# Group averages of a normalization on VectorE, offset products 512 columns wide, statistics of the first image by halves

**Trace summary.** The page is one execution under the profiler, slowest core; times in us unless marked ns, Lnnn a source line. Parts: engine busy times, 40 slices in busy tenths (PEclk is TensorE's granted clock), DMA queues, the critical chain, the costliest instruction groups (busy, mean ns, idle before and its releaser), DMA issues.

```text
span 1988.3 us, 29129 instructions
## 1 busy us (share of the span) xinstructions
PE 1977.9 (99%) x10016; PEld 1694.6 (85%) x10016; DVE 1621.5 (82%) x2261; ACT 1003.9 (50%) x1522; POOL 309.3 (16%) x328
## 2 busy tenths in 40 slices
PE   8999999999999999999999999999999999999999
PEld 7888888888888888888888888888888888888887
DVE  7797887978879688796987979788797887969868
ACT  6464454644545455454644546445464454545542
POOL 2030210302102020020201203021020210202001
PEclk8999999999999999999999999999999999999999
DMA  5423425244152431525233342341524315252232
GB/s 201 181 106 118 145 77 198 81 142 158 32 200 84 176 121 53 180 85 200 95 105 131 102 179 100 126 148 58 200 79 155 146 32 200 85 192 104 73 119 75
DMA packets 74203, 250.60 MB, mean 126 GB/s; under 512 B 13184, under 2 KB 14208, under 8 KB 65984
## 3 DMA queue, kind: packets, MB, share of 16 engines
q1 hardware_dynamic: 73488, 248.40, 35.3%
q0 software_dynamic: 688, 1.85, 0.3%
HBM read 209.20 MB, written 40.96 MB: 126 GB/s over the span
## 4 chain that ended last, share of the span: by engine, by line
PE 97%; DMA 1%; DVE 1%; SPq 0%; ACT 0%; POOL 0%; issue 0%; ACTq 0%
PE ps L374 32%; PE ps L375 32%; PE ps L376 32%; DMA pv_lo<-pv_keep 1%; DMA xs_b<-in_x 0%; PE ps L435 0%; DVE bn L259 0%; DMA pv_keep<-tot 0%; SPq L409 0%; ACT xs_a L321 0%; PE ps L287 0%; PE ps L267 0%; ACT xs_b L321 0%; DVE res L340 0%; DVE xs_a L342 0%
## 5 line engine op out<-in xcount | busy, mean ns | idle before, releaser
L374 PE MATMUL ps<-pt_hi,v_hi 128*128 128x512 f32 x1024 | 398.5, 389 | 0.0
L375 PE MATMUL ps<-pt_lo,v_hi 128*128 128x512 f32 x1024 | 398.5, 389 | 0.0
L376 PE MATMUL ps<-pt_hi,v_lo 128*128 128x512 f32 x1024 | 398.3, 389 | 0.0
L374 PE MATMUL ps<-g_hi,h_hi 128*128 128x512 f32 x896 | 348.5, 389 | 0.0
L375 PE MATMUL ps<-g_lo,h_hi 128*128 128x512 f32 x896 | 348.5, 389 | 0.0
L376 PE MATMUL ps<-g_hi,h_lo 128*128 128x512 f32 x896 | 348.5, 389 | 0.0
L374 PE MATMUL ps<-pv_hi,h_hi 128*128 128x256 f32 x896 | 256.1, 286 | 0.1
L375 PE MATMUL ps<-pv_lo,h_hi 128*128 128x256 f32 x896 | 253.6, 283 | 0.0
L376 PE MATMUL ps<-pv_hi,h_lo 128*128 128x256 f32 x896 | 253.5, 283 | 0.0
L1248 POOL PARTITION_ALL_REDUCE tot<-acc x32 | 70.3, 2198 | 1146.1 <-DVE acc L1044 1146.1
L376 PEld LDWEIGHTS ps<-pt_hi,v_lo 128*128 128x128 f32 x1024 | 192.3, 188 | 40.0
(11 more groups left out here) (141 smaller groups left out, 3405.7 us busy)
## 6 DMA issues: line engine op xcount, KB each, us to landing
res<-in_x SPq DMA_DIRECT2D x31, 1024.0 KB, 5.2
pv_hi<-pv_keep SPq DMA_DIRECT2D x16, 1792.0 KB, 7.3
pv_lo<-pv_keep SPq DMA_DIRECT2D x16, 1792.0 KB, 11.2
wm_hi<-wm_keep SPq DMA_DIRECT2D x15, 1792.0 KB, 7.3
wm_lo<-wm_keep SPq DMA_DIRECT2D x15, 1792.0 KB, 11.2
xs_b<-in_x SPq DMA_DIRECT2D x17, 1024.0 KB, 5.0
xs_a<-in_x SPq DMA_DIRECT2D x16, 1024.0 KB, 4.8
ob<-in_x SPq DMA_DIRECT2D x15, 1024.0 KB, 6.9
```

The costliest lines, as they stand in the source:

```text
L374: nc.tensor.matmul(ps[:, bank, cs], lh, rh, start=first, stop=False, skip_group_check=seeded)
L375: nc.tensor.matmul(ps[:, bank, cs], lh, rl, start=False, stop=False, skip_group_check=seeded)
L376: return nc.tensor.matmul(ps[:, bank, cs], ll, rh, start=False, stop=last, skip_group_check=seeded)
```

**Starting point.**

| what | before |
|---|---|
| time of the kernel, median of 3 | 1987.64 us |
| the profiled execution, its own time | 1990.04 us |
| its span in the trace | 1988.3 us |
| TensorE matmul busy | 1977.9 us, 99% |
| VectorE busy | 1621.5 us, 82% |
| ScalarE busy | 1003.9 us, 50% |
| GpSimd busy | 309.3 us, 16% |
| mean granted TensorE clock | 0.997 |
| the chain that ended last, TensorE's part | 97% |
| idle time of TensorE that ended with another engine's work | 6.4 us in 3 waits, all in the setup |

**Computes.**

```python
h = _group_norm(x, w, b)            # mean and variance over 16 channels x 1024 pixels
qkv = jnp.einsum('bchw,oc->bohw', h, qkv_w) + qkv_b[None, :, None, None]
q, k, v = jnp.split(qkv, 3, axis=1)   # each then (B, N, C)
attn = jax.nn.softmax(jnp.einsum('bnc,bmc->bnm', q, k) * scale, axis=-1)
h = jnp.einsum('bnm,bmc->bnc', attn, v)
h = jnp.einsum('bchw,oc->bohw', h, proj_w) + proj_b[None, :, None, None]
return x + h
```

**Change tried.** The averages over a group's 16 channels are made on VectorE: the four columns of channel sums stand in a 128 x 32 tile, which is transposed in blocks of 32 x 32, summed over runs of 16, scaled, spread back over the 16 and transposed again. The matmuls with gavg, their bank and their waits are gone. In the loop all 14 VectorE steps of it stand together behind the last low half of the first column half, GpSimd's coefficients move behind its first sum over the partitions, and ScalarE's normalization moves behind the exponentials of the second column half. In the setup the statistics start when the first half of the image has landed, and each of the two bias products becomes 12 matmuls with 512 columns, of the already split weights by a broadcast bias column; the resulting row (the same in all partitions) is copied by ScalarE, multiplied by a unit matrix on VectorE and summed, which leaves one value for each partition.

```diff
-        gavg = sb("gavg", [P, P])
+        ident = sb("ident", [P, P])
+        chan, chan_t, group_t, group = (sb(n, [P, SQ]) for n in ("chan", "chan_t", "group_t", "group"))
+        group_v, gsum = sb("group_v", [P, SQ]), sb("gsum", [P, SQ // GS])
+        gmean, vhalf = group[:, 0:CT], group_v[:, 0:CT]
...
-                dve.wait_ge(x_in, 32)
+                dve.wait_ge(x0a_in, 16)
+            if first and part == CT:
+                dve.wait_ge(x0b_in, 16)
...
-        def channel_means(dve, b):
-            dve.wait_ge(stat, at(b, STATS, 2 * CT))
-            nc.vector.reduce_sum(msum[:, :], bn4[:, :, :, 1], AX_X).then_inc(stat, 1)
-
-        def group_mean_mm(pe, b, bank):
-            pe.wait_ge(stat, at(b, STATS, 2 * CT + 1))
-            nc.tensor.matmul(ps[:, bank, 0:CT], gavg[:, :], msum[:, :], start=True, stop=True).then_inc(grp_mm, 1)
-
-        def group_deviation(dve, b, bank):
-            k = 2 * CT + 1
-            dve.wait_ge(grp_mm, at(b, 2, 1))
-            nc.vector.tensor_copy(gmean[:, :], ps[:, bank, 0:CT]).then_inc(stat, 1)
+        def over_groups(dve, b, k, out, scale, offset):
+
+            dve.wait_ge(stat, at(b, STATS, k))
+            nc.vector.transpose(chan_t[:, :], chan[:, :]).then_inc(stat, 1)
             dve.wait_ge(stat, at(b, STATS, k + 1))
+            nc.vector.reduce_sum(gsum[:, :], chan_t[:, :].rearrange("p (g s) -> p g s", s=GS), AX_X).then_inc(stat, 1)
+            dve.wait_ge(stat, at(b, STATS, k + 2))
+            nc.vector.tensor_scalar(group_t[:, :].rearrange("p (g s) -> p g s", s=GS),
+                                    gsum[:, :].unsqueeze(2).broadcast_to([P, SQ // GS, GS]),
+                                    scale, offset, ALU.mult, ALU.add).then_inc(stat, 1)
+            dve.wait_ge(stat, at(b, STATS, k + 3))
+            nc.vector.transpose(out[:, :], group_t[:, :]).then_inc(stat, 1)
+
+        def group_stats(dve, b):
+
+            k = 2 * CT
+            if isinstance(b, int) and b == 0:
+                dve.wait_ge(consts, 2)
+            dve.wait_ge(stat, at(b, STATS, k))
+            nc.vector.reduce_sum(chan[:, 0:CT], bn4[:, :, :, 1], AX_X).then_inc(stat, 1)
+            over_groups(dve, b, k + 1, group, 1.0 / (GS * SUBS), 0.0)
+            k += 5
+            dve.wait_ge(stat, at(b, STATS, k))
             nc.vector.tensor_tensor(dmean[:, :, :], bn4[:, :, :, 1],
...
-        def group_var_mm(pe, b, bank):
-            pe.wait_ge(stat, at(b, STATS, 2 * CT + 6))
-            nc.tensor.matmul(ps[:, bank, 0:CT], gavg[:, :], vsum[:, :], start=True, stop=True).then_inc(grp_mm, 1)
-
-        def rsqrt_seed(dve, b, bank):
-            dve.wait_ge(grp_mm, at(b, 2, 2))
-            nc.vector.tensor_scalar(vhalf[:, :], ps[:, bank, 0:CT], EPS, 0.5, ALU.add, ALU.mult).then_inc(stat, 1)
...
+            over_groups(dve, b, k + 4, group_v, 0.5 / (GS * SUBS), 0.5 * EPS)
...
         def output_offset(dve):
-            dve.wait_ge(vec_mm, 2)
-            nc.vector.tensor_tensor(obias[:, :], ps[:, O_BANK, 0:CT], bp[:, :], ALU.add).then_inc(vec_out, 1)
+            row_to_columns(dve, 1, obias)
+            dve.wait_ge(small_in, 4 * 16)
+            nc.vector.tensor_tensor(obias[:, :], obias[:, :], bp[:, :], ALU.add).then_inc(vec_out, 1)
+            dve.wait_ge(vec_out, 6)
+
+        def scores_offset(dve):
+            row_to_columns(dve, 0, gbias)
+            nc.vector.tensor_tensor(tbias[:, :], gbias[:, 2:4], gbias[:, 0:2], ALU.subtract).then_inc(vec_out, 1)
...
-        def vector_product(pe, w, vec, bank, js):
-
-            for j in js:
-                for t in range(CT):
-                    mm = nc.tensor.matmul(ps[:, bank, j:j + 1], w[:, 1, t, j * P:(j + 1) * P],
-                                          vec[:, t:t + 1], start=(t == 0), stop=(t == CT - 1))
-            if CT - 1 in js:
-                mm.then_inc(vec_mm, 1)
+        def offset_product(pe, pair, first, bank):
+
+            for t in range(CT):
+                left = [v[:, first + t:first + t + 1].broadcast_to([P, P]) for v in (bqkv_hi, bqkv_lo)]
+                mm = product(bank, left, (WS_HI[pair][:, 1, t, :], WS_LO[pair][:, 1, t, :]), t == 0, t == CT - 1)
+            mm.then_inc(vec_mm, 1)
+
+        def row_to_columns(dve, k, out):
+
+            dve.wait_ge(vec_ev, k + 1)
+            dve.wait_ge(consts, 5)
+            row, diag = (st[:, k, i, :].rearrange("p (j c) -> p j c", c=P) for i in range(2))
+            nc.vector.tensor_tensor(diag, row, ident[:, :].unsqueeze(1).broadcast_to([P, CT, P]),
+                                    ALU.mult).then_inc(vec_out, 1)
+            dve.wait_ge(vec_out, 3 * k + 1)
+            nc.vector.reduce_sum(out[:, :], diag, AX_X).then_inc(vec_out, 1)
+            dve.wait_ge(vec_out, 3 * k + 2)
...
-            sp.dma_start(xs_a[:, :, :], xv[0, :, 0:2, :]).then_inc(x_in, 16)
-            sp.dma_start(xs_b[:, :, :], xv[0, :, 2:4, :]).then_inc(x_in, 16)
+            sp.dma_start(xs_a[:, :, :], xv[0, :, 0:2, :]).then_inc(x0a_in, 16)
+            sp.dma_start(xs_b[:, :, :], xv[0, :, 2:4, :]).then_inc(x0b_in, 16)
...
         def pe_setup(pe):
             weight_product(pe, 0)
-            pe.wait_ge(small_in, 4 * 16)
-            vector_product(pe, raw0, bq, U_BANK, (0, 1))
-            pe.wait_ge(consts, 4)
-            group_mean_mm(pe, 0, NORM_BANK)
-            vector_product(pe, raw0, bq, U_BANK, (2, 3))
-            group_var_mm(pe, 0, NORM_BANK)
+            pe.wait_ge(bqkv_lod, 1)
+            offset_product(pe, 0, 0, U_BANK)
             weight_product(pe, 1)
             pe.wait_ge(wm_lod, 7)
+
+        def offset_row(act, k, bank):
+            act.wait_ge(vec_mm, k + 1)
+            nc.scalar.activation(st[:, k, 0, :], ps[:, bank, :], ACT.Copy).then_inc(vec_ev, 1)
...
                     weight_hi(act, 1, 3)
+                    offset_row(act, 0, U_BANK)
...
+                if p == P6:
+                    offset_row(act, 1, O_BANK)
...
+            group_stats(dve, 0)
...
             h_lo_half(dve, 0, P6)
+            scores_offset(dve)
             output_offset(dve)
             h_lo_half(dve, 0, P4)
...
                     pe.wait_ge(pv_raw, 1)
-                    vector_product(pe, raw1, bv, O_BANK, (0, 1))
-                if first and (s, p) == (0, P5):
-                    vector_product(pe, raw1, bv, O_BANK, (2, 3))
...
                 for i, p in V_ORDER:
-                    if nxt is not None and (i, p) == (0, P5):
-                        pe.wait_ge(v_out7, at(b, 4, 2 * r + 2))
-                        if r == 0:
-                            group_mean_mm(pe, nxt, STAT_BANK)
-                        else:
-                            group_var_mm(pe, nxt, STAT_BANK)
                     v_product(r, i, p)
             outputs(0)
...
             exponentials(1, 1)
-            if nxt is not None:
-                for j in range(CT):
-                    normalize(act, nxt, j)
             p_hi_half(1, 1)
             exponentials(1, 2)
             exponentials(1, 3)
             p_hi_half(1, 2)
             if nxt is not None:
+                for j in range(CT):
+                    normalize(act, nxt, j)
...
             p_lo_half(0, 3)
+            if nxt is not None:
+                group_stats(dve, nxt)
             shift(1, 0)
             shift(1, 1)
             shift(1, 2)
             shift(1, 3)
             running_sum(1, 0)
             p_lo_half(1, 0)
+            inverted(0)
             running_sum(1, 1)
             p_lo_half(1, 1)
             running_sum(1, 2)
             running_sum(1, 3)
-            inverted(0)
             p_lo_half(1, 2)
             if nxt is not None:
...
             max_over_partitions(0)
             max_over_partitions(1)
+            sum_over_partitions(0)
             if nxt is not None:
                 norm_coefs(pool, nxt)
-            sum_over_partitions(0)
             sum_over_partitions(1)
 
 
```

More of the change, by code:

```diff
@@ L99, in group_norm_attention @@
     Q = NT // 2
-    STATS = 2 * CT + 8
+    STATS = 2 * CT + 14
+    SQ = 32
     SUBS = 4
@@ L103, in group_norm_attention @@
     COEFS = 4 * NEWTON + 3
-    STAT_BANK = 7
     with ExitStack() as ctx:
@@ L144, in group_norm_attention @@
         acc, tot = sb("acc", [P, 2, CH]), sb("tot", [P, 2, CH])
-        gavg = sb("gavg", [P, P])
+        ident = sb("ident", [P, P])
+        chan, chan_t, group_t, group = (sb(n, [P, SQ]) for n in ("chan", "chan_t", "group_t", "group"))
+        group_v, gsum = sb("group_v", [P, SQ]), sb("gsum", [P, SQ // GS])
+        gmean, vhalf = group[:, 0:CT], group_v[:, 0:CT]
         gnw, gnb = sb("gnw", [P, CT]), sb("gnb", [P, CT])
         bqkv = sb("bqkv", [P, 3 * CT])
-        bq, bv = bqkv[:, 0:CT], bqkv[:, 2 * CT:3 * CT]
+        bqkv_hi, bqkv_lo = sb("bqkv_hi", [P, 3 * CT], F32R), sb("bqkv_lo", [P, 3 * CT], F32R)
         bp = sb("bp", [P, CT])
@@ L152, in group_norm_attention @@
         bn4 = bn[:, :, :, :].rearrange("p j a (s v) -> p j (a s) v", v=3)
```

(89 more changed lines are left out.)

**Effect.** Slower: a run takes 4.5% more time than it did.

The changed kernel took 2078.2 us (median of 4 runs, 2075.93 to 2079.07) beside 1987.74 us for the kernel before (4 runs, 1987.3 to 1987.95). The ratio is 1.0454, with a 95% interval of 1.0436 to 1.0472.

What follows compares the result with a forecast made beforehand. TensorE, busy 99% of the span and 97% of the chain of waits, was taken to bound the kernel. 1987.6 - 6.6 (loop group matmuls) - 6 (setup) = 1975.0 us, range 1969 to 1982.

Steps and rivals of the forecast that it cites:

- The group matmuls: Loop: two pairs of group matmuls leave each image, each costing 0.22 us; over 15 images this saves 6.6 us.
- The moved loop work should fit: Loop: second sum moves from 1843.70 to about 1850.5, next image's low halves 3 us later, some 2 us before TensorE needs them.
- The strongest way to slower: Loop: GpSimd's coefficients also start 6 to 10 us late; TensorE waits about 2 us an image, 2005 us; slower: chance 0.08.
- VectorE's 14 steps: Loop: 14 small VectorE steps of 0.2 us each, 2.9 us, delay the second half.
- The setup: Before the loop: wide bias products and related changes shorten it by 6 us, between 2 and 10.
- The wide products: Setup: twelve wide matmuls take 2.7 us; first product with group averages held TensorE 4.97; second should keep more clock than 0.53.
- the chain through the statistics: Setup: the chain through statistics, coefficients and normalization gains only about 2 us.

**Why the prediction was wrong.**

The main cause of the loss of 90 us is GpSimd's order. The change puts the 15 small coefficient operations between the two sums over the partitions, and behind an all-reduce GpSimd stood still for 7.1 us before the first of them (106.0 us in 15 images; in the image shown, 6.05 us of it with their input there), and for 5.95 us before the next all-reduce. The coefficients take 8.9 us in between (1792.89 to 1801.75). With the three moves of order alone (the coefficients between the two sums, the normalization behind the second half's exponentials, the first reciprocal earlier), and nothing else of the change, the kernel before took 2076.9 us; with the same order and the coefficients made on VectorE, so that GpSimd does all-reduces only in the loop, it took 1989.1 us. In the second of the pair the coefficients neither stand behind the first sum, nor meet the gap, nor are slow. How much each is worth was not run apart; in the trace of the changed kernel ScalarE waits 6.7 us at most for the coefficients, and 6.05 us pass between their input and their start, when the first sum is done. What TensorE loses is read from the same image: 2.44 and 2.85 us of waiting, and then a granted clock of 0.65 over the 4.82 us behind the second wait.

In the changed kernel itself the same step cured only half. With its coefficients on VectorE too, behind the averages, it took 2035.4 us, 43 us less than 2078.2 and still 46 us more than the kernel before. There 29 small steps, 7.39 us, stood ahead of the shifts of the second half, and TensorE waited for the first low half behind them (26.7 us in 15 images). A block of 4.96 us at that place cost nothing in the run of 1989.1 us, so the 14 averages alone (4.43 us) are not likely to; the changed kernel without the gap and with these 14 steps alone was not run.

The Trainium skill, page "GPSIMD Engine Reference", section 2.1 "Instruction dispatch", says that the first call of a freshly loaded kernel on GpSimd pays a load of about 6 us (it gives 5.95) and that no instruction in the profile shows it. The gap ahead of the second sum is of that size in the trace, 5.95 us in this image and 5.7 to 6.1 us in all of them; that it is such a load no run here shows, and the gap of 7.1 us in the other direction is longer.

Point by point:

- The group matmuls cost 0.22 us a pair, 6.6 us in all. Right: the V stage went from 20.59 to 20.15 us, 0.44 us an image.
- "The moved loop work should fit." This step failed and it decided the sign. It counted the gap in one direction only, before an all-reduce behind coefficients, and took the start of coefficients behind an all-reduce as free. In the kernel before they do start 0.1 us after their input, but that row could not show it: GpSimd had been idle for 10.93 us by then, and a gap of 7.1 us lies hidden in it. With the old order and the averages made early, so that the input comes sooner, the gap shows at the same place (106.9 us in 15 images). The forecast had the second sum 6.8 us later in its image and VectorE's low halves of the next image 3 us later, with 2 us to spare. Measured from the start of the V stage, the second sum came 10.6 us later (55.20 us instead of 44.58) and the first low half 8.5 us later, and VectorE stood 6.6 us before the sums of the next image.
- The strongest way to slower was this one (the coefficients too start 6 to 10 us late behind an all-reduce), with a price of 2 us an image and a chance of 0.08. The late start was in it, but the path to TensorE was another one and the price too small: 5.8 us an image measured, net of the 0.44 saved. The prediction let the harm run through the late second sum, but VectorE waits for the copy of a sum only once in the whole run (1.9 us); the harm runs through ScalarE, whose normalization waits for the coefficients. It left out that ScalarE's queue is in order, so that the high halves of the next image hold up the seed of the G stage (27 us in the 15 images), that the last low half of the exponentials stands behind the normalization (2.45 us an image), and that TensorE runs at a lower granted clock after such waits.
- VectorE's 14 steps were put at 2.9 us and took 4.4 us, one of them 1.55 us beside GpSimd's all-reduce where its twin took 0.18. That was not the cause: with the three moves of order alone and none of these steps the kernel before took 2076.9 us, and with the steps moved to an early place the changed kernel took 2076.95 us. The early place is not free either. With the old orders as well, so that only the averages and the setup are changed, the kernel took 1998.3 us, 9 us more than the kernel before: the V stage of an image took 21.07 us there, 0.92 us more than 20.15, 0.66 us of it a wait for a seed.
- The setup was forecast 6 us shorter and is 0.46 us longer up to the first maximum of the first image (101.76 us before, 102.22 after). One trace does not carry half a microsecond: three traces with the old setup have 99.72, 99.87 and 101.76 us there, four with the new one 101.60 to 102.22. None shows the gain. The wide products did what was said: TensorE starts the second weight product at 21.52 instead of 22.77 us, and the granted clock is 1.00 up to 50.85 us where it was 0.53 from 38.56 to 49.45. But the chain through the statistics did not gain its 2 us. The averages on VectorE took from 17.81 to 23.27 us beside a busy GpSimd, where the old way took from 19.95 to 23.31, so normalization started at 28.84 us instead of 28.90. TensorE, done sooner, waited instead (1.0, 0.2, 2.8 and 2.3 us), the third time for the seed that ScalarE starts at 42.13 us, behind the copy of the offset row, where the kernel before had it at 41.77, the last time for a VectorE step behind the unit-matrix work (41.97 to 45.10 us), and then ran at a granted clock of 0.59 from 50.85 to 55 us. All that it had won was given back, by waiting and by the lower clock.

The setup of the changed kernel, busy time by engine in three stretches. Columns: stretch, its length, busy of PE, PEld, DVE, ACT, POOL with counts, granted clock, share and rate of DMA.

```profile
36.00:42.86 6.86, 4.10 (x19) 2.91 (x17) 6.74 (x7) 6.04 (x8) 0.49 (x1) 1.00 0.84 355
42.86:50.85 7.99, 5.70 (x24) 4.42 (x25) 7.56 (x10) 4.04 (x7) 1.18 (x2) 1.00 0.00 1
50.85:55.00 4.15, 4.15 (x11) 3.22 (x12) 1.58 (x3) 3.24 (x6) 1.17 (x2) 0.59 0.56 192
```

VectorE is busy for 14.3 of the first two stretches' 14.85 us and TensorE for 9.8: the bound of the setup had passed to VectorE, and the change gave it more to do there.

**What to carry to other kernels.**

Before moving an operation on an engine, look at which kind of operation it will stand behind, and at how long the engine was idle at the old place: a start 0.1 us after its input proves that a switch is free only if the idle time before it was short. Keep GpSimd's all-reduces together and its small tensor operations together, or put the small ones on another engine where they lie on the path; here 15 small steps on VectorE, 5 us an image, were free, and the same steps between two all-reduces on GpSimd cost 88 us. The slack is soon used up: 29 steps at the same place, 7.4 us, left the changed kernel 46 us slower than the kernel before. Work taken off the bounding engine pays only up to the slack of the queue that takes it over: 14 steps in one early block made TensorE's V stage 0.9 us longer to save 0.44.

**What the runs showed of the hardware.**

GpSimd's stops at a change between all-reduce and tensor operations are steady. In the three kernels with coefficients between the sums they are 7.1 to 7.2 us on average (106.0, 108.1 and 106.5 us in 15 images) from the end of an all-reduce to the first tensor operation, and 5.9 to 6.0 us (88.6, 89.8 and 90.4 us in 15) from the last tensor operation to the next all-reduce; from the first maximum to the second it is 0.8 to 1.6 us, and there VectorE's result was waited for.

Idle time hid one of the two gaps and not the other. Behind 10.93 us of idle time the first tensor operation of the kernel before started 0.1 us after its input. But the first sum, which stands behind the coefficients there, started at 1834.47 us, 6.26 us after VectorE had finished its input, although GpSimd had been idle for 10.19 us; with the old orders and early averages it was 6.18 us behind 14.63 us of idle time. VectorE's last step ahead of that sum in the kernel before:

```profile
1826.80 1.41 DVE L1061 TENSOR_TENSOR acc<-acc,st 128x512 f32<-128x512 f32 x2
```

Some steps of VectorE and GpSimd took longer when they ran at the same time. In the changed kernel a 128 x 32 step of VectorE took 1.55 us beside an all-reduce and 0.18 us after it, but the seven other small steps within that all-reduce took 0.17 to 0.21 us. A 128 x 1024 subtraction took 3.15 us beside the second sum, and 1.23 us in the kernel before, where it ran alone. In the image shown GpSimd's 128 x 4 steps took 0.20 us each once VectorE stood idle (from 1800.16 us), and 0.48 to 1.25 us ahead of that; in the kernel before most of them took 0.20 us with VectorE busy, and 1.24 us where a 128 x 1024 subtraction of two tiles started beside them (1817.38 us).
